# Scores of the second stage as nine products of 128 columns, exponentials straight from PSUM

**Profiler page.** The page is one execution under the profiler, slowest core; times in us unless marked ns, Lnnn a source line. Parts: engine busy times, 40 slices in busy tenths (PEclk is TensorE's granted clock), DMA queues, the critical chain, the costliest instruction groups (busy, mean ns, idle before and its releaser), DMA issues. The chain is left out here.

```text
span 342.3 us, 5305 instructions; the slowest of 8 cores (340.3 to 342.3 us)
## 1 busy us (share of the span) xinstructions
PE 329.5 (96%) x1905; PEld 307.5 (90%) x1905; DVE 267.3 (78%) x564; ACT 173.8 (51%) x348; POOL 197.1 (58%) x241
## 2 busy tenths in 40 slices
PE   8999999999999999999999999999999999999990
PEld 8789889989989989989988988989999899989990
DVE  4778695737574867774868798889899999899796
ACT  1544562635529435528553686547446534815540
POOL 4115445511750794742889342524979996996971
PEclk9999999999999999999999999999999999999997
DMA  7884180020391000039300237310066010143222
GB/s 164 219 218 153 50 232 29 0 61 3 76 155 40 1 0 2 0 109 267 95 0 1 71 111 198 126 34 3 1 207 194 0 33 0 35 152 93 94 92 93
DMA packets 27338, 29.19 MB, mean 85 GB/s; under 512 B 1328, under 2 KB 27056, under 8 KB 27312
## 3 DMA queue, kind: packets, MB, share of 16 engines
q1 hardware_dynamic: 27168, 28.65, 29.9%
q10 hardware_dynamic: 144, 0.20, 0.2%
HBM read 23.34 MB, written 5.51 MB: 84 GB/s over the span
## 5 line engine op out<-in xcount | busy, mean ns | idle before, releaser
L668 DVE TENSOR_TENSOR pt_lo<-pp,pt_hi 128x512 fp32r<-128x512 f32 x48 | 32.4, 683 | 26.8 <-ACT pt_hi L481 26.7
L943 POOL TENSOR_TENSOR val_lo<-val,val_hi 128x384 fp32r<-128x384 f32 x31 | 30.2, 982 | 39.1 <-ACT val_hi L488 38.5
L481 ACT CAST pt_hi<-pp 128x512 fp32r<-128x512 f32 x48 | 28.1, 586 | 48.0 <-PE pp L376 47.9
L1270 PE MATMUL l_pq<-kept_w_hi,ht_split 128*128 128x384 f32 x144 | 48.8, 339 | 0.6 <-issue 0.6
L1271 PE MATMUL l_pq<-kept_w_lo,ht_split 128*128 128x384 f32 x144 | 48.4, 336 | 0.0
L1272 PE MATMUL l_pq<-kept_w_hi,ht_split 128*128 128x384 f32 x144 | 48.4, 336 | 0.0
L488 ACT CAST val_hi<-val 128x384 fp32r<-128x384 f32 x32 | 16.1, 514 | 32.0 <-DVE val L681 31.8
L1855 POOL TENSOR_TENSOR l_val_lo<-l_val,l_val_hi 128x384 fp32r<-128x384 f32 x24 | 25.6, 1094 | 9.3 <-ACT l_val_hi L1363 9.3
L1270 PEld LDWEIGHTS l_pq<-kept_w_hi,ht_split 128*128 128x128 f32 x144 | 27.1, 188 | 0.9 <-issue 0.9
L1271 PEld LDWEIGHTS l_pq<-kept_w_lo,ht_split 128*128 128x128 f32 x144 | 27.1, 188 | 0.0
L1272 PEld LDWEIGHTS l_pq<-kept_w_hi,ht_split 128*128 128x128 f32 x144 | 27.1, 188 | 0.0
(11 more groups left out here) (249 smaller groups left out, 1058.2 us busy)
## 6 DMA issues: line engine op xcount, KB each, us to landing
xres<-in_x SPq DMA_DIRECT2D x4, 768.0 KB, 6.9
xin<-x_scratch SPq DMA_DIRECT2D x4, 768.0 KB, 6.9
xin<-in_x SPq DMA_DIRECT2D x3, 768.0 KB, 9.5
x_scratch<-xres SPq DMA_DIRECT2D x3, 768.0 KB, 3.7
adj_tr<-in_adj_t SPq DMA_DIRECT2D x8, 256.0 KB, 5.1
adj_n<-in_adj SPq DMA_DIRECT2D x8, 256.0 KB, 7.3
l_xres<-x_scratch SPq DMA_DIRECT2D x2, 768.0 KB, 8.1
out<-l_xres SPq DMA_DIRECT2D x2, 768.0 KB, 4.4
```

The lines of the kernel that those rows point to most:

```text
L481: act.copy(pt_hi[:, m, w, :], bank[:]).then_inc(pt_hi_ready[s], 1)
L668: dve.tensor_tensor(pt_lo[:, m, w, :], bank[:], pt_hi[:, m, w, :].bitcast(F32), ALU.subtract).then_inc(empty, 1)
L943: pool.tensor_tensor(val_lo[:, i, 0:H], val[:, i, :], val_hi[:, i, 0:H].bitcast(F32), ALU.subtract).then_inc(val_lo_ready[s], 1)
L1270: pe.matmul(out_ap, l_hi, r_hi, start=(first and n == 0), stop=False)
```

**Old kernel.**

| what | value |
|---|---|
| time, median of 3 runs | 347.39 us |
| time of the profiled execution | 344.02 us |
| its span, slowest core (all: 340.3 to 342.3 us) | 342.3 us |
| TensorE matmuls, busy | 329.5 us (96%), 1905 instructions |
| VectorE busy | 267.3 us (78%) |
| ScalarE busy | 173.8 us (51%) |
| GpSimd busy | 197.1 us (58%) |
| mean granted TensorE clock, slowest core | 0.994 |

**Reference program.**

```python
h = jnp.maximum(_layernorm(x), 0.0)
u = jnp.einsum('bld,bmd->blm', h, h) / jnp.sqrt(384)      # the scores
p = jax.nn.softmax(u, axis=-1)
delta = p * adjacency
attn = delta / (jnp.sum(delta, axis=2, keepdims=True) + 1e-10)
h_left, h_self, h_right = (h @ W.T + b for each of the three weights)
ctx = where(j > i, attn, 0) @ h_left + diag(attn)[..., None] * h_self + where(j < i, attn, 0) @ h_right
x = x + relu((ctx - mean(ctx)) / sqrt(var(ctx) + 1e-12) * gamma + beta)
```

**Patch.** The scores use the three products of each chunk directly, as the values do: high by high, high by low and low by high, 128 columns each, all nine of a graph summed in one PSUM area of 128 columns. ScalarE's exponential reads that area instead of `e` and frees the bank. ScalarE's copies of the cross half, TensorE's turning back and VectorE's two additions per half are gone, with their semaphores; VectorE's masks wait for the two banks to be freed. In the last iteration the exponentials now come ahead of the first two copies of values. The core of the diff:

```diff
@@ scores (TensorE)
-                        cut, at = slice(i * S, (i + 1) * S), (i % 2) * 2 * S
-                        for k in range(KC):
-                            mm = pe.matmul(bank[:, at:at + 2 * S].rearrange("p (w j) -> p w j", w=2), ht_hi[:, k, cut],
-                                           ht_split[:, :, k, cut], start=(k == 0), stop=(k == KC - 1))
+                        cut, at = slice(i * S, (i + 1) * S), (i % 2) * S
+                        mm = split_product(bank[:, at:at + S], [
+                            ((ht_hi[:, k, cut], ht_lo[:, k, cut]), (ht_hi[:, k, cut], ht_lo[:, k, cut])) for k in range(KC)])
                     mm.then_inc(full, 1)
-            def turn_cross(t, table):
...
-                        tr = pe.transpose(bank[:, at:at + S], u_cross[:, i, :], ident[:])
-                    tr.then_inc(cross_turned, 1)
@@ iteration (ScalarE)
-                crosses(table)
-                for i in range(G):
-                    _, _, summed, use = bank_of(("u", i // 2), table)
-
-                    act.wait_ge(summed, use)
-                    ex = act.activation(e[:, i, :], e[:, i, :], ACT.Exp, scale=SCALE, accum_out=z_sum[:, t % 2, i:i + 1])
-                ex.then_inc(e_ready, 1)
+                for i in range(G):
+                    bank, full, empty, use = bank_of(("u", i // 2), table)
+                    at = (i % 2) * S
+
+                    act.wait_ge(full, use)
+                    ex = act.activation(e[:, i, :], bank[:, at:at + S], ACT.Exp, scale=SCALE, accum_out=z_sum[:, t % 2, i:i + 1])
+                    if i % 2:
+                        ex.then_inc(empty, 1)
@@ last_iteration (ScalarE)
-                crosses(table)
+                exponentials(0)
+                exponentials(1)
                 last_high(LEFT, 0)
-                exponentials(0)
                 last_high(RIGHT, 0)
-                exponentials(1)
@@ sum_scores (VectorE), and its calls
-                    dve.tensor_tensor(e[:, two, :], u_cross[:, two, :], u[:, :, 0, :], ALU.add).then_inc(u_step, 1)
-                    dve.wait_ge(u_step, 2 * t + half + 1)
-                    dve.tensor_tensor(e[:, two, :], e[:, two, :], u[:, :, 1, :], ALU.add).then_inc(empty, 1)
@@ masked (VectorE); edges, in the last iteration, likewise for its half
-                dve.wait_ge(e_ready, t + 1)
+                for half in range(2):
+                    _, _, exponentials_done, use = bank_of(("u", half), table)
+                    dve.wait_ge(exponentials_done, use)
```

More of the change, by code:

```diff
@@ L1068, in l1_phase @@
         own = sb("own", [P, G, HV])
-        u_cross = sb("u_cross", [P, G, S])
         e = sb("e", [P, G, S])
@@ L1100, in l1_phase @@
         masks_ready = sem("masks_ready")
-        cross_copied, cross_turned = sem("cross_copied"), sem("cross_turned")
-        u_step, e_ready = sem("u_step"), sem("e_ready")
         diag_ready, et_masked = sem("diag_ready"), sem("et_masked")
@@ L1347, in iteration @@
                         values(t, job[1], job[2], table)
-                        if job[1:] == (LEFT, 0):
-                            turn_cross(t, table)
                     else:
@@ L1425, in exponentials @@
                     for i in range(HALF[part].start, HALF[part].stop):
[L1426 to L1430, removed]
+                        bank, full, empty, use = bank_of(("u", part), table)
+                        at = (i % 2) * S
+                        act.wait_ge(full, use)
+                        ex = act.activation(e[:, i, :], bank[:, at:at + S], ACT.Exp, scale=SCALE, accum_out=z_sum[:, t % 2, i:i + 1])
+                        if i % 2:
+                            ex.then_inc(empty, 1)
                 def last_high(w, i):
@@ L1571, in before_scale, with masked @@
                                              ALU.add).then_inc(before_step, 1)
-            def sum_scores(t, table):
+            def masked(t, table):
                 for half in range(2):
[L1576 to L1579, removed]
-                    dve.tensor_tensor(e[:, two, :], u_cross[:, two, :], u[:, :, 0, :], ALU.add).then_inc(u_step, 1)
-                    dve.wait_ge(u_step, 2 * t + half + 1)
-                    dve.tensor_tensor(e[:, two, :], e[:, two, :], u[:, :, 1, :], ALU.add).then_inc(empty, 1)
-            def masked(t, table):
-                dve.wait_ge(e_ready, t + 1)
+                    _, _, exponentials_done, use = bank_of(("u", half), table)
+                    dve.wait_ge(exponentials_done, use)
                 dve.wait_ge(masks_ready, t + 1)
@@ L1616, in iteration @@
                 value_out(LEFT, 0, table)
-                sum_scores(t, table)
                 if t == 0:
@@ L1727, in edges @@
                 def edges(part):
-                    dve.wait_ge(e_ready, t + part + 1)
+                    _, _, exponentials_done, use = bank_of(("u", part), table)
+                    dve.wait_ge(exponentials_done, use)
                     dve.tensor_tensor(ea[:, HALF[part]], e[:, HALF[part]], adj_tr[:, HALF[part]], ALU.mult).then_inc(et_masked, 1)
```

**Effect.** Slower: a run takes 3.0% more time than it did.

The changed kernel takes 357.56 us (median of 5 runs, 357.35 to 357.88) against 347.29 us for the kernel before beside it: 1.0304 times as long, with a 95% interval of 1.0273 to 1.0334, or 10.3 us more.

The account below looks back on a forecast made before the run. The prediction took TensorE to bound the second stage: 6.1 us more a group, 24 us over four groups, less some 2 us of vanished waits, made 22 us more, 369 us, between 349 and 374; slower had chance 0.89.

Parts of the forecast that it names:

- the price of a short product: Second-stage scores: each of the 36 added 128-column products likeliest costs 0.22 us, 7.9 us a group, 6.1 more than before.
- work on TensorE counts in full: Second stage: TensorE, busy 20.85 of 21.60 us, sets the pace, so its added or removed work moves the time fully.
- the open term: Second-stage scores: price of split-value products under 256 columns, absent from the trace; considered from 59 ns to 0.25 us each.
- no longer hide its weight load: Scores, dearest case: 0.19 us load plus 0.06 for columns, 0.25 us a product, 9.0 us a group.
- the same sum: TensorE per group: 36 products of 128 columns added, less 1.77 us for twelve 256-column products and four turnings removed.
- the lower bound: Scores: 59 ns a product, 2.1 us a group, 0.3 us more; with all 1.9 us of waits removed, 346.7 us.
- the pace of the four turnings back: Scores: 88 ns a product, 3.2 us a group; short products overlapping as turnings do gives 353 us, chance about a third.
- about 2 us of waits would vanish: Second stage: sparing VectorE and ScalarE gives back some 2 us of TensorE's waits, 1.3 at input turning, 0.6 at scores.

**Why the prediction was right in direction and wrong in size.**

The prediction was 369 us, 22 us more, and the measurement 10.3 us more. The main cause of the measured rise is that TensorE, which sets the pace, has 36 score products of 128 columns a group in place of twelve of 256, and each costs 0.11 us, set by its 128 weight columns, nearly what one of 256 columns cost (0.118 us). The step that failed is the price of a short product, put at 0.22 us. The measured time lies inside the stated range, 349 to 374 us, because the range spans nearly all the prices named, from 59 to 250 ns.

The accounts of core 1 over the four groups of the second stage, in us, read from the starts of the matmuls; the last column is the changed kernel with the twelve products put back and their cross half left unused:

| part | before | changed | twelve products put back |
|---|---|---|---|
| scores | 5.9 | 16.1 | 5.9 |
| turning back (4 x 0.35) | 1.4 | 0 | 0 |
| all the rest, waits among it | 103.5 | 104.1 | 101.7 |
| sum, first score to last matmul | 110.8 | 120.2 | 107.6 |

Rows of the trace before that the prediction didn't use bear on the price: twelve turnings of 128 columns in the first stage, with what follows them and the mean record (272 ns), then their loads and those of the twelve products of 256 columns (start in us, length in us).

```profile
57.81 1.47 PE L365 MATMUL pp<-ident,c 128*128 128x128 f32 x12
59.04 0.43 PE L374 MATMUL pq<-kept_w_hi,ht_hi_a 128*128 128x384 f32 x1
...
L365 PE MATMUL pp<-ident,c 128*128 128x128 f32 x12 | 1.5, 272 | 0.0
```

```profile
57.71 1.34 PEld L365 LDWEIGHTS pp<-ident,c 128*128 128x128 f32 x12
...
252.35 1.52 PEld L1282 LDWEIGHTS l_pp<-ht_split 128*128 128x128 f32 x12
```

- **That work on TensorE counts in full: right.** The scores rose by 16.1 - 5.9 = 10.2 us and the turning fell by 1.4, 8.8 together; the span of cores 0 to 3 rose by 9.6 us. With the old products put back the kernel took 341.76 us against 344.61 before it, so what else the change does saves time by itself.
- **That the trace had no product of the split values under 256 columns, and that its price was the open term: right.** The sum hung on it. But turnings have 128 weight columns and 128 columns too, and a run of twelve of them stood in the trace.
- **That such a product would no longer hide its weight load, 0.19 us for the load and 0.06 for the columns, taken at 0.22 us: wrong, by a factor of two.** It measured 0.11 us. The step took the length of a load's record for the time that the load keeps TensorE from the next. Loads still overlap with what runs: in the changed kernel they start 0.11 us apart with records of 0.19 us. The trace before had it already: the loads of the twelve 256-column products, records of 0.19 us each, took 1.52 us together, (1.52 - 0.19) / 11 = 0.12 us from one to the next. With 0.11 in the same sum, 36 x 0.11 - 1.77 = 2.2 us a group, the four groups give 8.8 us.
- **That in proportion to its columns it would be 59 ns, the lower bound: right as a bound, but not reached.** Columns don't set the price below 256. Each product cut into two of 64 columns still took 0.11 us apiece, while products added with 64 weight columns and 128 of their own took 0.06 us. So the price fits the greater of two terms: 0.11 us for 128 weight columns, and 0.056 to 0.059 us for each 128 columns that run through (0.118 us at 256 and 0.174 us at 384). The runs tie the first term to the number of weight columns; that it is the load which takes this time is the reading that fits the loads' starts, 0.11 us apart. By the Trainium skill, "TensorE: Matmul & The Clock Gate", section "LDWEIGHTS (loading the stationary operand)", a load goes by the weight columns, an estimate of 107 ns for 128 and 53 ns for 64. The runs' 111 ns bear out the first; their 60 ns agree with the second, but the products' own 128 columns would take about as long.
- **That the pace of the four turnings back was 88 ns each, one of the cheaper cases: misread.** The 0.35 us run from the first turning to the start of the next value product, which came only some 0.03 us after the fourth turning and then took 0.26 us in place of 0.17. From turning to turning it is (0.60 - 0.27) / 3 = 0.11 us, with 0.60 us for the four together and 0.27 us for one record. The twelve turnings above say the same: (1.47 - 0.27) / 11 = 0.109 us, and their loads, with records of 0.14 us, start (1.34 - 0.14) / 11 = 0.109 us apart. So the price of a product of 128 columns, within 2 ns, stood in the trace before.
- **That about 2 us of waits would vanish: wrong in the changed kernel.** TensorE waits 1.9 us for VectorE there, as much as it waited for VectorE and ScalarE before. With the old products put back 1.3 us of them did vanish. VectorE now waits 13.2 us for value products where it waited 2.6, and yet the low parts of the next scores still come 0.6 us late, twice. Why the relief doesn't reach that end of the group was not tried and stays open; it is 1.3 us of waits (1.9 against 0.6), and 2.4 us in all the rest (104.1 against 101.7).

**What to carry to other kernels.**

Where TensorE sets the pace, price a product, and a load, by the distance between starts and not by the records, as the greater of two terms: the weight columns, here 0.11 us for 128 of these 4-byte types, and the columns that run through, so splitting into narrow products with 128 weight columns each multiplies the loads and saves nothing. Take the distance within a run of one kind: over a run of four, the start of what follows came 0.08 us early, and 0.11 us looked like 0.088. A wide product whose extra half must be turned back can be the cheaper one: twelve products, four turnings and VectorE's additions cost TensorE 1.77 us a group, the nine direct products of each graph 3.97. What relieves the other engines is worth at most TensorE's waits for them, here 1.9 us, and was worth 1.3 without the added products.

**What was not expected of the hardware.**

In products of 64 columns the granted clock fell to 1.2 GHz on all eight cores, on core 5 while TensorE was busy without a gap, and the price of a product went from 0.111 to 0.213 us; at 128 columns on cores 0 to 3 of the changed kernel's profile it stayed at 2.4 GHz. So very narrow products can cost twice: by their number, and by the clock of what follows them. Behind the 64-column products of core 5 a value product of 384 columns took 0.32 us in place of 0.174, and the kernel took 392.4 us in its fastest run, where the added products alone, 4.0 us a group at the full clock, would have made 357.56 + 16 = 373.5.
